# Gathers that wait for their own tile's slots, an activation table loaded ahead, and a last tile in two halves

## The chip, the cores and the metric

The kernel runs on one core of a Trainium2 chip. The metric is the device time of one execution in microseconds (us). The engines work side by side and meet at semaphores: PE multiplies matrices, DVE, ACT and POOL work elementwise, SP, ACT and POOL issue DMAs.

## The reference

Two residual layers, each an attention and a feed-forward part, over x of 32 batches of 100 tokens of 256 values (3,200 tokens, 25 tiles of 128):

```
x = x + tanh(g_xattn[0]) * softmax_attention(layernorm(x), ctx, ctx)      # with low-rank additions to Q, K, V
x = x + tanh(g_ffn[0])   * experts(layernorm(x))                          # 8 experts, hidden 1024
x = x + tanh(g_xattn[1]) * linear_attention(layernorm(x), ctx, ctx)       # no softmax
x = x + tanh(g_ffn[1])   * quantized_ffn(layernorm(x))                    # 256 -> 1024 -> 256, gelu
```

Each token is served by one expert, the one with the higher number among its two best scores (in the expert loop the later one overwrites the earlier one). The quantized part rounds every row to 127 steps of its own largest value, so between its two matrix products it needs the maximum over a row of 1024.

The kernel numbers the experts the other way round. On the inputs of this case the router sends 400, 508, 862, 649, 393, 324, 64 and 0 tokens to the kernel's experts 0 to 7.

## The kernel before

There are three stages, each a loop in software pipeline on all engines.

Stage 1 (33 steps) is the softmax attention, a batch a step, and with it the router.

Stage 2 works through 32 slots of up to 128 tokens, one expert each. Slots 0 to 7 are planned early from the first 15 tiles; the rest is planned (`plan_b` on DVE, its pieces filled in between the copies of the first steps) when all tiles are routed. A slot holds tokens of one expert in the order of their numbers, and the slots go by expert. For slot s POOL gathers the token rows (L541), DVE normalizes them (L1483) and copies the expert's first weights (L1476), PE makes the hidden layer (L814, `h_products`) and the output (L822, `y_products`), ACT applies relu (L1049), DVE adds the bias (L1531), and ACT stores the slot's 128 rows to DRAM (L1041). Slots that no token uses are empty: PE skips their products, at a branch on a register that it loads from the plan (L834, L853), while DVE, ACT and POOL do their part of them all the same. A store counts on one of two semaphores, `y_stored[0]` for even and `y_stored[1]` for odd slots.

Stage 3 (37 steps) takes a tile a step through a pipeline ten steps deep: POOL adds the tile's expert outputs to X by an indirect DMA from the stored slots (`gather`, L579), DVE takes its statistics (L1652, L1622), POOL makes the scale and shift from them (`norm_scale`, `norm_shift`, L584 to L590), ACT normalizes (L1098), PE transposes (L670), and then the linear attention (L879, L889) and the quantized feed-forward part follow: f1 (PE, L937), bias (DVE, L1634), gelu (ACT, L1123), row maximum (DVE, L1604) and two small operations (L1610, L1616), codes (ACT, L1109), transpose (PE, L869), copy (ACT, L1103), f2 (PE, L905), output (DVE, L1600), store.

At the seam between the stages POOL's queue stands in this order: a wait, for each parity, until as many slots are stored as the plan uses (L575, a register load and a wait), gathers of tiles 0 to 3, scale and shift of tiles 0 and 1, gather of tile 4; then, in the step of each later tile t, its gather:

```
for r, s in enumerate(y_stored):
    ge_alone(pool, s, pool.value_load(used[0:1, r:r + 1], min_val=16 * 12, max_val=16 * SLOTS // 2))
...
for t in range(4):
    gather(t)
for t in range(2):
    norm_scale(t)
    norm_shift(t)
gather(4)
```

A gather of tile t also waits until that of tile t - 2 has landed. `ge_alone` is a wait in an instruction of its own (L321). `keep_busy` (L628) is a number of matmuls whose result nobody reads.

Of the kernel before, what the change touches and what calls it, by code (L numbers as in the profile page):

```python
# [8 lines left out]
I32 = mybir.dt.int32  # L9
# [66 lines left out]
def flamingo_kernel(nc, x, xT_in, ctx_pack, small, w_qk, w_vo, low, gate, w1m, b1m, w2m, b2m, w1l, b1l, w2l, b2l, gamma, beta, out):  # L76
# [8 lines left out]
    with ExitStack() as stack:  # L85
# [95 lines left out]
        used_f = sb("used_f", [1, 4])  # L181
        used = sb("used", [1, 2 + E], I32)
# [173 lines left out]

        block = stack.enter_context(nc.Block())

        @block.sync
        def _(sp):  # L360
# [95 lines left out]
            for b in range(RING3):  # L456
                if b == 0 or behind_ctx[b] > behind_ctx[b - 1]:
                    at_end = sp.value_load(used[0:1, 2 + behind_ctx[b]:3 + behind_ctx[b]], min_val=CA, max_val=SLOTS)
                    ge_alone(sp, h1_done, at_end)
                load_ctx3(b)  # L460
            at_end = sp.value_load(used[0:1, 2 + B1_LAST:3 + B1_LAST], min_val=CA, max_val=SLOTS)
# [17 lines left out]
        def _(pool):  # L479
# [94 lines left out]
            for r, s in enumerate(y_stored):  # L574
                ge_alone(pool, s, pool.value_load(used[0:1, r:r + 1], min_val=16 * 12, max_val=16 * SLOTS // 2))  # L575
# [16 lines left out]
            for t in range(4):  # L592
                gather(t)
# [3 lines left out]
            gather(4)  # L597
            for step in range(STEPS3):
# [10 lines left out]
                if (t := tile_at(step, 0)) is not None and t >= 5:  # L609
                    gather(t)  # L610
# [12 lines left out]
        def _(pe):  # L623
# [201 lines left out]
            def step2(g, j):  # L825
# [72 lines left out]
            for step in range(STEPS3):  # L898
                if step in (NT + 5, NT + 6):
                    keep_busy(14, 1)  # L900
                if (t := tile_at(step, 7)) is not None:
                    pe.wait_ge(hqT_ready, t + 1)
                    ge(pe, out_ready, t)
                    for c in range(HC):
                        last = mm(PS[:, 7, 0:D], hqT[:, c, :], w2q[:, c, :], start=(c == 0), stop=(c == HC - 1))  # L905
# [5 lines left out]
                if (t := tile_at(step, 6)) is not None:  # L911
                    pe.wait_ge(hq_ready, t + 1)
                    ge(pe, hqT_ready, t)
                    turn_codes(6, hq, HC).then_inc(th_done, 1)
# [17 lines left out]
                if (t := tile_at(step, 4)) is not None:  # L932
# [6 lines left out]
                    last.then_inc(f1_done, 1)  # L939
# [9 lines left out]
        def _(act):  # L949
# [109 lines left out]
            steps(act, step2, 2, SLOTS, ends=1, head=2)  # L1059

# [21 lines left out]
            for step in range(STEPS3):  # L1082
# [17 lines left out]
                if (t := tile_at(step, 6)) is not None:  # L1100
                    act.wait_ge(th_done, t + 1)
                    ge(act, f2_done, t)
                    nc.scalar.activation(flat(hqT[:, :, :]), bank_h(6, HC * P),  # L1103
                                         ACT.Identity, bias=code_zero[:, :]).then_inc(hqT_ready, 1)
                batches(step, 2)
                if (t := tile_at(step, 5)) is not None:
                    act.wait_ge(h2s_done, t + 1)
                    ge(act, th_done, t)
                    nc.scalar.activation(hq[:, :], hg[:, t % 2, :], ACT.Identity, bias=code_bias[:, :],  # L1109
                                         scale=amh[:, t, 2:3]).then_inc(hq_ready, 1)  # L1110
# [9 lines left out]
                if (t := tile_at(step, 4)) is not None:  # L1120
                    act.wait_ge(hb_ready, t + 1)
                    ge(act, hq_ready, t - 1)
                    nc.scalar.activation(hg[:, t % 2, :], hb[:, :], ACT.Gelu).then_inc(gelu_done, 1)  # L1123

        @block.vector
        def _(dve):
# [204 lines left out]
            def plan_b(piece):  # L1331
# [70 lines left out]
                elif piece == 31:  # L1402
                    ins = v.tensor_scalar(used_f[0:1, 0:1], bcum[0:1, E - 1:E], 0.5, CA / 2 - 0.25, ALU.mult, ALU.add)
                elif piece == 32:
                    ins = v.tensor_scalar(used_f[0:1, 1:2], used_f[0:1, 0:1], MAGIC, MAGIC, ALU.add, ALU.subtract)
                elif piece == 33:
                    ins = v.tensor_scalar(used[0:1, 1:2], used_f[0:1, 1:2], 16.0, None, ALU.mult)
                elif piece == 34:
                    ins = v.tensor_scalar(used_f[0:1, 2:3], used_f[0:1, 1:2], -16.0, 16.0 * CA, ALU.mult, ALU.add)
                elif piece == 35:  # L1410
# [299 lines left out]
```

## Time and profile before

| what | us |
|---|---|
| runs of the kernel | 584.0, 590.66, 590.54; median 590.54 |
| the profiled execution | 584.24 |
| its span, first to last instruction | 582.5 |
| stage 3, from the first transpose of a tile (401.4) to the end | 181.1 |

Times in the rows below are of the profiled execution, from the start of its span. The columns of each view are told where it first stands. L numbers are lines of the kernel before. A row of a chain of waits is work, a DMA, or "issue" (time in which nothing that the profile shows was waited for); PEq, POOLq and so on are the sequencers of the engines.

### The profile page before, as it was taken

What the parts mean: (1) busy time and instruction counts of PE and PEld (TensorE: products, weight loads), DVE (VectorE), ACT (ScalarE), POOL (GpSimd) and SP (SyncE); (2) the same over time, 40 slices, a digit from 0 to 9 for tenths busy, and PEclk for the clock granted to TensorE, in tenths of its full rate; (3) what the DMA queues carried; (4) which work ended last, traced back from release to release, by engine and by line L of the source; (5) the groups of instructions that cost most, each with busy time, mean ns of one, the idle gap of its engine ahead of it and who ended that gap; (6) DMA issues with size and microseconds to landing.
All of it is one profiled execution on the core that took longest, in us unless ns stands there. A gap on an engine that the chain in (4) does not pass through costs nothing.

```text
span 582.5 us, 13297 instructions
## 1 busy us (share of the span) xinstructions
PE 550.3 (94%) x4186; PEld 487.6 (84%) x4187; DVE 350.8 (60%) x1082; ACT 303.9 (52%) x801; POOL 196.8 (34%) x381
## 2 busy tenths in 40 slices
PE   8989999999999999999999999966889999999987
PEld 6868888887888889999999999956778888887855
DVE  3665655567766753333333333343489999998984
ACT  2334554554422333333333333344499999988975
POOL 3112211111342111111111111128577777776340
PEclk8999999999999999999999999986999999999989
DMA  8996699886228918222131212143766767761001
GB/s 309 422 371 220 240 278 353 273 268 209 95 70 319 367 44 330 59 90 89 49 128 36 89 36 89 38 175 64 225 166 164 224 172 206 209 189 40 29 20 37
DMA packets 33010, 98.89 MB, mean 170 GB/s; under 512 B 3849, under 2 KB 20144, under 8 KB 30016
## 3 DMA queue, kind: packets, MB, share of 16 engines
q1 hardware_dynamic: 22896, 86.41, 43.1%
q0 software_dynamic: 5264, 7.53, 6.8%
q10 hardware_dynamic: 4800, 4.31, 2.2%
q8 instruction: 28, 0.46, 0.3%
q14 instruction: 22, 0.18, 0.1%
HBM read 85.21 MB, written 13.02 MB: 169 GB/s over the span
## 4 chain that ended last, share of the span: by engine, by line
PE 78%; DVE 7%; DMA 6%; ACT 4%; issue 3%; POOL 1%; DVEq 1%; ACTq 0%; POOLq 0%; SPq 0%
PE PS L822 16%; PE PS L814 16%; PE PS L720 6%; PE PS L889 6%; PE PS L700 6%; PE PS L879 6%; PE PS L937 3%; PE PS L731 3%; PE PS L691 3%; PE PS L905 2%; DMA out<-W2A 2%; PE PS L869 2%; PE PS L670 2%; PE PS L733 1%; PE PS L709 1%
## 5 line engine op out<-in xcount | busy, mean ns | idle before, releaser
L1049 ACT ACTIVATE WK<-PS,WK 128x128 f32<-128x128 f32 x256 | 72.4, 370 | 145.6 <-PE PS L814 103.5
L814 PEld LDWEIGHTS PS<-WK 128*128 128x128 f32 x928 | 107.2, 192 | 3.1 <-issue 2.2
L814 PE MATMUL PS<-WK 128*128 128x128 f32 x928 | 109.0, 276 | 0.2 <-DVE WK L1476 0.2
L822 PE MATMUL PS<-W2A,WK 128*128 x464 | 105.5, 380 | 2.3 <-issue 1.4
L822 PEld LDWEIGHTS PS<-W2A,WK 128*128 128x128 f32 x464 | 85.9, 190 | 14.2 <-issue 3.7
L951 ACT ACTIVATE WK<-PS 128x200 f32<-128x200 f32 (+2 forms) x162 | 50.7, 340 | 81.7 <-PE PS L709 37.9
L1476 DVE COPY WK<-W1A 128x512 f32 x128 | 49.5, 430 | 36.9 <-PE PS L814 33.1
L1531 DVE SCALAR_TENSOR_TENSOR WK<-PS,tg,b_bc 128x256 f32<-128x256 f32 x32 | 15.5, 484 | 76.0 <-PE PS L822 71.2
L889 PE MATMUL PS<-W2A,W1A 128*128 128x100 f32 (+1 forms) x384 | 49.0, 278 | 0.7 <-ACT W2A L951 0.7
L889 PEld LDWEIGHTS PS<-W2A,W1A 128*128 128x128 f32 (+1 forms) x384 | 46.6, 194 | 2.9 <-ACT W2A L951 1.2
L539 POOL COPY idx_c<-tok_u 128x1 uint32 (+1 forms) x24 | 4.4, 181 | 127.3 <-DVE WK L1483 118.9
L879 PE MATMUL PS<-W2A,W1A 128*128 128x100 f32 (+1 forms) x384 | 46.0, 270 | 1.4 <-ACT W2A L951 1.4
L879 PEld LDWEIGHTS PS<-W2A,W1A 128*128 128x128 f32 (+1 forms) x384 | 43.8, 186 | 3.5 <-ACT W2A L951 2.4
L579 POOL DMA_INDIRECT X<-slot_outputs,pos_u x25 | 41.4, 1656 | 13.6 <-issue 12.3
L951 ACT ACTIVATE W2A<-PS 128x200 f32<-128x200 f32 (+2 forms) x130 | 35.8, 326 | 15.2 <-PE PS L879 8.5
L554 POOL TENSOR_TENSOR ve<-X,eps_t 128x1 f32<-128x1 f32 x25 | 4.8, 194 | 99.0 <-DVE X L1585 99.0
L1634 DVE SCALAR_TENSOR_TENSOR W2A<-PS,inv,W2A 128x1024 f32<-128x1024 f32 x25 | 32.0, 1282 | 6.5 <-PE PS L937 6.3
L1543 DVE TENSOR_REDUCE negmax<-PS 100x1 f32<-100x361 f32 x32 | 17.0, 531 | 31.2 <-PE PS L700 31.2
L1109 ACT ACTIVATE W2A<-W2A,code_bias,rt 128x1024 f32<-128x1024 f32 x25 | 31.1, 1243 | 1.8 <-DVE rt L1616 1.8
L1604 DVE TENSOR_REDUCE rt<-W2A 128x1 f32<-128x1024 f32 x25 | 30.2, 1210 | 2.6 <-ACT W2A L1123 2.6
L720 PE MATMUL PS<-WK,W2A 128*128 128x100 f32 (+1 forms) x240 | 31.0, 279 | 0.1
L937 PE MATMUL PS<-w1q,W2A 128*128 128x512 bf16 x100 | 26.6, 390 | 2.8 <-ACT W2A L1093 2.7
(263 smaller groups left out, 1045.7 us busy)
## 6 DMA issues: line engine op xcount, KB each, us to landing
W1A<-in_ctx_pack SPq DMA_DIRECT2D x44, 745.0 KB, 4.6
W2A<-in_ctx_pack SPq DMA_DIRECT2D x20, 745.0 KB, 5.8
W1A<-in_w1m SPq DMA_DIRECT2D x8, 1024.0 KB, 9.5
W2A<-in_w2m SPq DMA_DIRECT2D x8, 1024.0 KB, 10.5
slot_outputs<-WK ACTq DMA_DIRECT2D x32, 128.0 KB
out<-W2A SPq DMA_DIRECT2D x25, 128.0 KB
token_rows<-X SPq DMA_DIRECT2D x2, 1290.0 KB, 9.8
token_rows<-X SPq DMA_DIRECT2D x3, 645.0 KB, 8.3
```

Of the source, the lines that this page charges most:

```text
L579: gp.indirect_dma_start(X[:, t, 0:D], None, y_dram, bass.IndirectOffsetOnAxis(pos_u[:, t:t + 1], 0), compute_op=ALU.add).then_inc(yg_in[t ...
L700: last = mm(PS[0:S, SB[b % 2], 0:SK], qT[:, k, at0:at0 + S], ring1[b % RING][:, k * SK:(k + 1) * SK], start=(k == 0), stop=(k == KC - 1))
L720: last = mm(PS[:, 4, c * S:(c + 1) * S], ring1[b % RING][0:kn, at0:at0 + P], pT[0:kn, b % 2, k, :], start=(k == 0), stop=(k == 2))
L814: last = mm(PS[:, half, c * P:(c + 1) * P], w1s[k][:, cols], xsT[:, k, :], start=(k == 0), stop=(k == KC - 1))
L822: last = mm(PS[:, 4, 0:D], hT[:, c, :], W2[:, e, c, :], start=(c == 0), stop=(c == HC - 1))
L879: last = mm(PS[0:kn, 1, k * S:(k + 1) * S], ring3[b % RING3][:, c * SK + k0:c * SK + k0 + kn], xn3T[:, c, at0:at0 + S], start=(c == 0), st ...
L889: last = mm(PS[:, 2, c * S:(c + 1) * S], ring3[b % RING3][0:kn, at0:at0 + P], s1T[b % 2][0:kn, k, :], start=(k == 0), stop=(k == 2))
L937: last = mm(PS[:, 4 + half, :], xqT[:, k, :], w1q[:, k, half * 512:(half + 1) * 512], start=(k == 0), stop=(k == KC - 1))
L951: return nc.scalar.activation(dst, src, ACT.Copy, **kw)
L1049: last = nc.scalar.activation(hT[:, n, :], PS[:, half, c * P:(c + 1) * P], ACT.Relu, bias=b1s[:, r, n:n + 1])
L1476: last = v.tensor_copy(w1s[k][:, cols], W1[:, e, k, cols])
L1634: v.scalar_tensor_tensor(hb[:, :], flat(PS[:, 4:6, :]), inv1[:, t:t + 1], b1_bc, ALU.mult, ALU.add).then_inc(hb_ready, 1)
```

## The change

**Waits of the gathers.** The plan now holds for each tile the highest slot that serves it: PE transposes the table of slots (two transposes, in steps 6 and 7 of stage 2), DVE takes the maximum over a tile's tokens and turns it into a count of pairs of slots, slot // 2 + 1, times 16. Gathers 0 to 5 each load their tile's count and wait until both semaphores have reached it; after scale and shift of tiles 0 and 1, POOL waits for the maximum over all tiles. Gathers 4 and 5 stand ahead of the first `norm_scale`, and each later gather one step earlier than before. Five one-element operations of the old plan go.

**Table.** ACT runs a gelu on one column at the end of stage 2, with nothing waiting for it.

**Last tile.** For tile 24, f1 to f2 go in two halves of 512 columns, each with its own count; the two row maxima are joined by one more operation. The `keep_busy` before its f2 goes from 14 to 4 matmuls.

**Small moves.** The multiplication of `gb2_bc` goes from the seam into step 4 of stage 3. In stage 2 PE loads the second register of a slot inside the branch, so not for an empty slot.

```
-            for r, s in enumerate(y_stored):
-                ge_alone(pool, s, pool.value_load(used[0:1, r:r + 1], min_val=16 * 12, max_val=16 * SLOTS // 2))
+            pool.wait_ge(plan_seq, SEQ_B + 6)
+
+            def rows_stored_for(t):
+                pairs = pool.value_load(used[0:1, t:t + 1], min_val=16, max_val=16 * SLOTS // 2)
+                for s in y_stored:
+                    ge_alone(pool, s, pairs)
...
-            for t in range(4):
+            for t in range(6):
+                rows_stored_for(t)
                 gather(t)
             for t in range(2):
                 norm_scale(t)
                 norm_shift(t)
-            gather(4)
+            rows_stored_for(NT)
...
-                if (t := tile_at(step, 0)) is not None and t >= 5:
+                if (t := tile_at(step, -1)) is not None and t >= 6:
                     gather(t)
...
                 if isinstance(g, int) and 2 * g + j == 6:
+                    pe.wait_ge(place_ready, NT // U)
+                    nc.tensor.transpose(PS[0:NT, 3, 64:64 + P], slot_f[:, 0:NT], ident)
                     invert_plan(3, 0, NT, CB)
+                if isinstance(g, int) and 2 * g + j == 7:
+                    pe.wait_ge(plan_seq, SEQ_B + 2)
+                    nc.tensor.transpose(PS[0:1, 3, 200:200 + NT], slot_f[0:NT, 0:1], ident[0:NT, 0:NT]).then_inc(inv_done, 1)
...
-                        e = pe.value_load(expert_of[0:1, bass.ds(s, 1)], min_val=0, max_val=E - 1)
                         with pe.If(expert < E):
+                            e = pe.value_load(expert_of[0:1, bass.ds(s, 1)], min_val=0, max_val=E - 1)
                             y_products(s, e)
...
-                if step in (NT + 5, NT + 6):
+                if step == NT + 5:
                     keep_busy(14, 1)
+                if step == NT + 6:
+                    keep_busy(4, 1)
...
             steps(act, step2, 2, SLOTS, ends=1, head=2)
+            nc.scalar.activation(ebias[:, 0:1], nhalf[:, :], ACT.Gelu)
...
-                    nc.scalar.activation(hg[:, t % 2, :], hb[:, :], ACT.Gelu).then_inc(gelu_done, 1)
+                    for n, cols in enumerate(halves_of(t)):
+                        act.wait_ge(hb_ready, t + 1 + n)
+                        nc.scalar.activation(hg[:, t % 2, cols], hb[:, cols], ACT.Gelu).then_inc(gelu_done, 1)
...
+            def last_slots():
+                v.tensor_reduce(slot_f[0:NT, 0:1], PS[0:NT, 3, 64:64 + P], AX, ALU.max).then_inc(plan_seq, 1)
+
+            def gather_waits():
+                row = used_f[0:1, 0:NT]
+                dve.wait_ge(inv_done, 3)
+                v.tensor_scalar(row, PS[0:1, 3, 200:200 + NT], 0.5, -0.25, ALU.mult, ALU.add).then_inc(plan_seq, 1)
+                dve.wait_ge(plan_seq, SEQ_B + 3)
+                v.tensor_scalar(row, row, MAGIC, MAGIC, ALU.add, ALU.subtract).then_inc(plan_seq, 1)
+                dve.wait_ge(plan_seq, SEQ_B + 4)
+                v.tensor_reduce(used_f[0:1, NT:NT + 1], row, AX, ALU.max).then_inc(plan_seq, 1)
+                dve.wait_ge(plan_seq, SEQ_B + 5)
+                v.tensor_scalar(used[0:1, 0:NT + 1], used_f[0:1, :], 16.0, 16.0, ALU.mult, ALU.add).then_inc(plan_seq, 1)
...
-            dve.wait_ge(bc_in, 16 * 3)
-            v.tensor_scalar(gb2_bc, gb2_bc, tg[:, 3:4], None, ALU.mult).then_inc(gb2_seq, 1)
-
             for step in range(STEPS3):
+                if step == 4:
+                    dve.wait_ge(bc_in, 16 * 3)
+                    v.tensor_scalar(gb2_bc, gb2_bc, tg[:, 3:4], None, ALU.mult).then_inc(gb2_seq, 1)
...
-                    v.tensor_reduce(amh[:, t, 0:1], hg[:, t % 2, :], AX, ALU.max, apply_absolute_value=True).then_inc(amh_done, 1)
+                    for n, cols in enumerate(halves_of(t)):
+                        dve.wait_ge(gelu_done, t + 1 + n)
+                        v.tensor_reduce(amh[:, t, 2 * n:2 * n + 1], hg[:, t % 2, cols], AX, ALU.max, apply_absolute_value=True).then_inc(amh_done, 1)
+                    if t == NT - 1:
+                        dve.wait_ge(amh_done, t + 2)
+                        v.tensor_tensor(amh[:, t, 0:1], amh[:, t, 0:1], amh[:, t, 2:3], ALU.max).then_inc(amh_done, 1)
```

The bias (L1634), the codes (L1109), the transposes (L869), the copy (L1103) and the two products of tile 24 are cut in halves in the same way.

On POOL, at the seam, the queue of the kernel before runs from the register loads for the two waits to the first scale (in these rows TENSOR_LOAD and ISA are the register load, DMA with X<-slot_outputs is a gather, and yg_in is the landing of a gather).

```order
L575 TENSOR_LOAD used
L575 ISA x2
L575 TENSOR_LOAD used [waits y_stored0]
L575 ISA x2
L579 DMA X<-slot_outputs,pos_u 128x256 [waits y_stored1]
L579 DMA X<-slot_outputs,pos_u 128x256
L579 DMA X<-slot_outputs,pos_u 128x256 [waits yg_in0]
L579 DMA X<-slot_outputs,pos_u 128x256 [waits yg_in1]
L584 TENSOR_TENSOR ve<-mv,eps_t 128x1 [waits mv3_ready]
```

The same place of the kernel changed, from the third gather on.

```order
L586 DMA X<-slot_outputs,pos_u 128x256 [waits y_stored0,y_stored1,yg_in0]
L580 TENSOR_LOAD used
L580 ISA x2
L586 DMA X<-slot_outputs,pos_u 128x256 [waits y_stored0,y_stored1,yg_in1]
L580 TENSOR_LOAD used
L580 ISA x2
L586 DMA X<-slot_outputs,pos_u 128x256 [waits y_stored0,y_stored1,yg_in0]
L580 TENSOR_LOAD used
L580 ISA x2
L586 DMA X<-slot_outputs,pos_u 128x256 [waits y_stored0,y_stored1,yg_in1]
L591 TENSOR_TENSOR ve<-mv,eps_t 128x1 [waits mv3_ready]
```

Six gathers stand ahead of the first scale where four stood, each behind a register load and behind both counts of stores.

On ACT, the end of the kernel changed: the last tile's gelu, codes and copies (the copy of 1024 between them is tile 23's).

```order
L1158 ACTIVATE W2A<-W2A 128x512 [waits hb_ready,hq_ready]
L1158 ACTIVATE W2A<-W2A 128x512 [waits hb_ready]
L1135 ACTIVATE W2A<-PS,code_zero 128x1024 [waits f2_done,th_done]
L1142 ACTIVATE W2A<-W2A,code_bias,rt 128x512 [waits th_done,h2s_done]
L1142 ACTIVATE W2A<-W2A,code_bias,rt 128x512
L1132 ACTIVATE W2A<-PS,code_zero 128x512 [waits th_done,f2_done]
L1132 ACTIVATE W2A<-PS,code_zero 128x512 [waits th_done]
```

Each of gelu, codes and copy was one instruction of 1024 for this tile.

## Rows read from the trace of the kernel before

**Rows 1.** Page, costliest groups: count | busy us, mean ns | idle before

```profile
L822 PE MATMUL PS<-W2A,WK 128*128 x464 | 105.5, 380 | 2.3 <-issue 1.4
```

**Rows 2.** Busy time by stretch: PE, PEld, DVE, ACT, POOL, granted clock, DMA

```profile
200.00:350.00 150.00, 149.25 (x1038) 138.95 (x1038) 58.47 (x166) 52.08 (x185) 24.93 (x41) 1.00 0.30 103
...
395.00:405.00 10.00, 7.17 (x62) 6.56 (x63) 3.09 (x10) 4.38 (x14) 8.06 (x14) 0.67 0.43 75
...
450.00:550.00 100.00, 96.47 (x883) 85.86 (x882) 91.40 (x234) 91.05 (x175) 71.68 (x137) 1.00 0.58 156
```

**Rows 3.** Chain that ended last, at the seam: start, duration, what

```profile
388.19 1.72 DMA slot_outputs<-WK
...
390.02 0.30 POOLq L575
...
390.62 0.80 issue
...
393.48 4.23 DMA X<-slot_outputs,pos_u
...
400.77 0.61 ACT W2A L1098
```

**Rows 4.** Timeline of ACT at the seam: the store of slot 29

```profile
391.83 0.34 ACTq L1041 DMA_DIRECT2D slot_outputs<-WK  x1
```

**Rows 5.** Timeline of DVE: slot 29's output, and the first wait of stage 3

```profile
391.18 0.48 DVE L1531 SCALAR_TENSOR_TENSOR WK<-PS,tg,b_bc 128x256 f32<-128x256 f32 x1 [0.22 <-issue]
...
412.44 0.48 DVE L1607 SCALAR_TENSOR_TENSOR X<-PS,tg,X 128x256 f32<-128x256 f32 x1 [6.06 <-PE PS L929]
```

**Rows 6.** Timeline of POOL at the seam

```profile
382.16 1.02 POOL L541 DMA_INDIRECT MN<-token_rows,idx_c  x1 [0.79 <-POOL idx_c L539]
391.42 1.75 POOL L579 DMA_INDIRECT X<-slot_outputs,pos_u  x1 [8.25 <-issue]
393.48 1.71 POOL L579 DMA_INDIRECT X<-slot_outputs,pos_u  x1 [0.30 <-issue]
...
397.97 1.53 POOL L579 DMA_INDIRECT X<-slot_outputs,pos_u  x1 [0.69 <-DMA X<-slot_outputs,pos_u]
```

**Rows 7.** Line 575's register loads: count, ns min/median/max, first and last start

```profile
L575 POOLq TENSOR_LOAD <-used x2: 299/408/517, 382.1 to 390.0; - x2
```

**Rows 8.** Timeline of ACT around the first gelu

```profile
421.32 0.66 ACT L951 ACTIVATE W2A<-PS 128x256 f32<-128x256 f32 x2
422.00 1.28 ACT L1123 ACT_TABLE_LOAD   x1
```

**Rows 9.** Chain that ended last, the last tile

```profile
570.72 0.88 PE PS L937 x4
...
571.62 1.29 DVE W2A L1634
...
572.93 1.07 ACT W2A L1123
...
574.02 1.23 DVE rt L1604
...
575.28 0.16 DVE rt L1610
...
575.66 1.25 ACT W2A L1109
...
576.96 0.64 PE PS L869 x8
...
577.62 1.12 ACT W2A L1103
...
578.79 1.06 PE PS L905 x8
```

**Rows 10.** Groups by line and shape, 450 to 550 us: 256 columns

```profile
L1643 DVE TENSOR_REDUCE rt<-W2A 128x1 f32<-128x256 f32 x16 | 6.7, 420 | 0.5
...
L1086 ACT ACTIVATE W2A<-W2A,code_bias,rt 128x256 f32<-128x256 f32 x15 | 9.1, 609 | 0.9 <-DVE rt L1649 0.9
```

More of the change, by code:

```diff
@@ L180, in flamingo_kernel @@
         last_of = sb("last_of", [1, SLOTS], I32)
-        used_f = sb("used_f", [1, 4])
-        used = sb("used", [1, 2 + E], I32)
+        used_f = sb("used_f", [1, NT + 1])
+        used = sb("used", [1, NT + 1 + E], I32)
         id_b = sb("id_b", [P, SLOTS])
@@ L904, in _ @@
                     for c in range(HC):
+                        if t == NT - 1 and c == HC // 2:
+                            pe.wait_ge(hqT_ready, t + 2)
                         last = mm(PS[:, 7, 0:D], hqT[:, c, :], w2q[:, c, :], start=(c == 0), stop=(c == HC - 1))
@@ L938, in _ @@
                                       start=(k == 0), stop=(k == KC - 1))
-                    last.then_inc(f1_done, 1)
+                        if half == 1 or t == NT - 1:
+                            last.then_inc(f1_done, 1)
                 batches(step, 3)
@@ L1102, in _ @@
                     ge(act, f2_done, t)
-                    nc.scalar.activation(flat(hqT[:, :, :]), bank_h(6, HC * P),
-                                         ACT.Identity, bias=code_zero[:, :]).then_inc(hqT_ready, 1)
+                    if t == NT - 1:
+                        for half, bk in enumerate((6, 3)):
+                            act.wait_ge(th_done, t + 1 + half)
+                            cols = slice(half * HC // 2, (half + 1) * HC // 2)
+                            nc.scalar.activation(flat(hqT[:, cols, :]), bank_h(bk, HC // 2 * P),
+                                                 ACT.Identity, bias=code_zero[:, :]).then_inc(hqT_ready, 1)
+                    else:
+                        nc.scalar.activation(flat(hqT[:, :, :]), bank_h(6, HC * P),
+                                             ACT.Identity, bias=code_zero[:, :]).then_inc(hqT_ready, 1)
                 batches(step, 2)
@@ L1108, in _ @@
                     ge(act, th_done, t)
-                    nc.scalar.activation(hq[:, :], hg[:, t % 2, :], ACT.Identity, bias=code_bias[:, :],
-                                         scale=amh[:, t, 2:3]).then_inc(hq_ready, 1)
+                    for cols in halves_of(t):
+                        nc.scalar.activation(hq[:, cols], hg[:, t % 2, cols], ACT.Identity, bias=code_bias[:, :],
+                                             scale=amh[:, t, 2:3]).then_inc(hq_ready, 1)
                 batches(step, 3)
@@ L1519, in step2 @@
                     tokens_b()
+                    last_slots()
+                if isinstance(g, int) and 2 * g + j == 8:
+                    gather_waits()
                 if before:
@@ L1633, in _ @@
                     ge(dve, gelu_done, t)
-                    v.scalar_tensor_tensor(hb[:, :], flat(PS[:, 4:6, :]), inv1[:, t:t + 1],
-                                           b1_bc, ALU.mult, ALU.add).then_inc(hb_ready, 1)
+                    for n, cols in enumerate(halves_of(t)):
+                        dve.wait_ge(f1_done, t + 1 + n)
+                        v.scalar_tensor_tensor(hb[:, cols], flat(PS[:, 4:6, :])[:, cols], inv1[:, t:t + 1],
+                                               b1_bc[:, cols], ALU.mult, ALU.add).then_inc(hb_ready, 1)
                 if (t := tile_at(step, 5)) is not None:
```

36 lines of the change are left out of this document (17 added, 19 removed).

## Prediction

> **What bounds the kernel now.** I read the groups of the page first, then busy time by stretch, then the chain of waits where the stretches show a hole, and at last the timelines of the engines that meet there.
>
> The output products of stage 2 stand 464 times, 16 a slot, so 29 slots are used: 0 to 28 [rows 1]. The token counts give the same: rounded up to 128, the eight experts take 4, 4, 7, 6, 4, 3, 1 and 0 slots. Slots 29 to 31 are empty.
>
> By stretch, PE is full in stage 2 (149.25 of 150 us) and nearly so in stage 3 (96.47 of 100), and between the two stages there is a hole: 7.17 of 10 us busy from 395 to 405, much of that filler matmuls, at a granted clock of 0.67, a mix of 1.2 and 2.4 GHz [rows 2]. What lengthens the hole lengthens the program, since the stages on both sides have no slack to give back.
>
> The chain through the hole is a single file [rows 3]: slot 28 is stored (issued 388.19, landed 1.72 later), POOL loads a register, issues gathers, and a gather takes 4.23 from its issue to its landing; scale and shift follow, and the first normalization of ACT starts at 400.77. The second thing that counts is the last tile, where every step waits for the one before.
>
> **The change part by part.**
>
> *Which slot a gather waits for.* Slots go by expert, so the last used slot, 28, holds the 64 tokens of expert 6. Routing the inputs of the case, 22 of the 25 tiles have at least one token there; the others are tiles 5, 17 and 21, with highest slots 25, 26 and 27. Tiles 0 to 4 all need slot 28, and tile 5 stands behind them in the queue. So no gather can start earlier: this part removes nothing.
>
> It adds a wait instead. The count is in pairs: slot 28 gives 28 // 2 + 1 = 15 pairs, and both parities must reach 15, so slot 29, which is empty, must be stored too. Before, the odd parity had to reach 14. The store of slot 29 is issued at 391.83 [rows 4], and by the 1.72 of slot 28's it lands at 393.55. It follows DVE's output of slot 29 at 391.18, which waited for no other engine [rows 5], so the register load that PE saves on empty slots does not bring it forward. The register is loaded long before, so what is left from the landing to the gather is 0.04 for two waits and the 0.80 of issue that stood ahead of the first gather before [rows 3]. It starts at 393.55 + 0.04 + 0.80 = 394.39 instead of 391.42 [rows 6]: **+3.0**.
>
> *Two more gathers ahead of the first scale.* A gather waits for the one two before it: 4.23 of flight and 0.26 to the next start. The rows show 393.48 to 397.97 for two, 4.49 [rows 6]. Gathers 4 and 5 add that once: **+4.5**. Behind them on POOL's queue wait scale and shift of tile 0, for those ACT's normalization, and for that PE with all of stage 3. The lower bound is two issues without waiting for a landing, 2 x (1.71 + 0.30) = 4.0. The register loads of each gather I cost at nothing: the first of line 575's two loads began at 382.1 [rows 7], while the indirect DMA of 382.16 was still to run for 1.02 [rows 6], so POOL's sequencer works ahead of a DMA that is being made. If it does not, each gather pays from 390.02 to 391.42, 1.40, behind the 1.71 of the one ahead: 3.1 a gather instead of 2.24, and over five of them 4.3 more.
>
> The Trainium skill (DMA: Bandwidth & Descriptors, Anatomy of one DMA — SWDGE (gpsimd) path) fits a transfer from POOL as 2.0 us plus bytes over 436 GB/s, 2.3 us for the 128 KB here; the 4.23 of rows 3 is nearly twice that, so the trace decides. By the Trainium skill a gather would have landed before the next but one is issued, and the two would cost the 4.0 above, 0.5 less in the sum. The same section says that DMA engines do not wait on semaphores, the issuing sequencer does, so a gather that waits holds up all of POOL's queue, which speaks against this change; the trace agrees, with the fourth gather, at 397.97, released by a landing [rows 6].
>
> *Clock.* PE will stand idle longer ahead of stage 3 than before. A granted clock of 0.67 over 395 to 405 [rows 2] is 6.6 us at half, which would cost 3.3 if all of it lay on PE's work; part of it already does. I take 0, and half of that, 1.7, as the bound on each side.
>
> *Table.* The load takes 1.28, and starts at 422.00 when ACT's last copy ends at 421.98 [rows 8]; the first gelu is in the chain. The dummy gelu loads it in the hole, where ACT has nothing to do. What is late next is the normalized codes of the following tile, queued on ACT behind the gelu, and they move with it. **-1.2**, between 0 (PE finds another wait) and -1.3.
>
> The Trainium skill (ScalarE: Activation LUTs, What ACT_TABLE_LOAD costs) counts 1.28 for the load and 1.38 for a drain with each switch, 2.66 in all. In rows 8 no pause stands ahead of the load; by the Trainium skill the table would save 1.4 more.
>
> *Last tile.* The chain of rows 9 is one instruction at a time. Half of a row of 1024 costs more than half: DVE's maximum takes 0.42 for 256 columns and 1.23 for 1024, so 0.68 for 512; ACT's codes take 0.61 and 1.25, so 0.82 [rows 9, 10]. By the same slopes the bias takes 0.75, the gelu 0.65, the copy 0.70. The first half of f1 is there 0.44 sooner, at 571.16. Then bias 571.18 to 571.93 and to 572.68; second gelu 572.70 to 573.35; second maximum 573.38 to 574.06; joining, as the small operation of 0.16, to 574.24; the two small operations as before; codes 574.64 to 575.46 and to 576.28; second transpose to 576.65; second copy, behind the first, to 577.67; second half of f2 (0.53) to 578.25. Before, it ended at 579.85: -1.6. Successive ACT instructions overlap a little: **-1.7**, between -1.0 and -2.2. The shorter filler stays under the copy.
>
> *The rest.* Two transposes by PE in stage 2, which is full: **+0.2**. Their waits come late: what DVE has to do for the second ends a step (7 us) ahead. DVE's five new operations replace five, under a full PE. The `gb2_bc` multiplication falls into DVE's wait of 6.06 ahead of 412.44 [rows 5]: 0. Gathers a step earlier change no order inside a step of POOL: 0.
>
> *Sum.* +3.0 + 4.5 - 1.2 - 1.7 + 0.2 = +4.8. The profiled execution took 584.24, with a span of 582.5; so it would take 589.0. It stands with the lowest of the runs shown, 584.0; the others are 590.54 and 590.66, and nothing in one profile tells them apart. I base the forecast on the mean of all four, 587.4: 592.2, in round numbers **592**. On the median, 590.54, it would be 595.3.
>
> **The rivals.**
>
> *The seam gets shorter* (the other side). If the first six tiles need no late slot, their gathers run under slots 26 to 28 and land before 391. Then tile 0 waits only for the empty slots. The first of them takes 3.64 (store to store, 388.19 to 391.83), three at that rate last until 399.1, and the whole way from the first gather to the first normalization is 9.35; so between 1.7 and 9.35 goes, and I take the middle, 5.5: -5.5 - 1.2 - 1.7 + 0.2 = -8.2, or 579. It wins from the point where tiles 0 to 4 all have a highest slot of 27 or lower and the pairs end at 14. Against it stand 29 used slots in the trace [rows 1] and the 64 tokens spread over the tiles. For it stands only that my routing could differ from the kernel's.
>
> *The register loads do not run ahead.* Then the seam takes 4.3 more, and PE's longer pause 1.7: +10.8, or 598. For it: after a register load and a wait, 0.80 passed before the gather [rows 3]. Against: rows 7.
>
> *The delay is absorbed.* The six tiles are all there when stage 3 starts, so its first steps could run faster and catch up: -1.2 - 1.7 + 0.2 = -2.7, or 584.7. Against it: what DVE waits for in the first steps, until 412.44, is a transpose of PE [rows 5] and no gather, so the first steps run at PE's pace already.
>
> *The table load hides more than its row.* If ACT's queue also runs dry around the load, 1.3 more goes: 590.7. Against: ACT's copy ends 0.02 ahead of it [rows 8]. This is what the Trainium skill's section on the table load (ScalarE: Activation LUTs) would give.
>
> **How the numbers follow.** The forecast has 0.62, the shorter seam 0.08, serial loads 0.14, the absorbed delay 0.10, the larger table load 0.06. The range: the forecast's own terms span +2 to +8, on bases from 584 to 590.6, and serial loads reach +10.8 on the mean; 585 to 600 leaves out most of the shorter seam and an edge of the absorbed delay. A difference of 2% (about what a measurement of this kernel can tell from no change) is 11.7: faster by that needs more than the shorter seam gives, 0.04; slower by that needs serial loads on the higher base, 0.09; within it, 0.87.
>
> **What would show it.** In the profile of the changed kernel: POOL's first gather starts some 6.2 after the store of slot 28 is issued and less than 1 after slot 29's lands, not 3.2 after slot 28's issue; six gathers follow at 2.2 each (3.1 if the loads are serial); ACT's first normalization comes 20 after that issue, not 12.6. ACT has a table load in the hole and none at the first gelu. From f1 of the last tile to the end of f2 it takes some 7.5 instead of 9.1. The forecast is wrong if the first gather starts before slot 28 is stored, if the seam grows while stage 3 shrinks by as much, or if PE's granted clock stays at half well into stage 3.

## The result, and the profile after

| | median us | runs | lowest to highest |
|---|---|---|---|
| kernel before | 587.50 | 20 | 583.25 to 593.38 |
| kernel changed | 590.52 | 20 | 588.17 to 596.02 |

The ratio is 1.0072 with a 95% interval from 1.005 to 1.0095: the changed kernel is slower by 2.9 to 5.6 us, 4.2 in the middle, which is within 2%. The ratio leaves out runs in a slower state of the chip, so it is not the quotient of the two medians of all runs, which is 1.0051 or 3.0 us. The profiled execution took 591.51, with a span of 589.7.

Two profiled executions cannot be compared by their spans here. DVE's output of slot 0, ahead of which the change does nothing, starts at 180.81 in the profile of before and at 184.59 in that of after. So distances are compared, from one instruction to a later one of the same execution.

The page of after has the seam where it was, in slices 27 and 28, and deeper. The rows are busy tenths of the two engines and PE's granted clock.

```profile
PE   9989999999999999999999999963999999999977
...
POOL 3020410101332112111111111107478778777431
PEclk9998999999999999999999999995899999999999
```

The stages on both sides are as full as before. Busy time by stretch (columns as in [rows 2]; the last three are PE's granted clock, the share of the DMA engines and GB/s):

```profile
200.00:350.00 150.00, 149.21 (x1047) 138.96 (x1046) 59.76 (x170) 51.58 (x182) 24.80 (x41) 1.00 0.32 112
395.00:405.00 10.00, 4.19 (x34) 3.54 (x34) 4.62 (x14) 6.40 (x20) 5.16 (x4) 0.55 0.32 66
405.00:415.00 10.00, 3.27 (x21) 2.96 (x19) 1.81 (x6) 1.48 (x3) 7.83 (x14) 0.50 0.41 54
...
450.00:550.00 100.00, 97.74 (x906) 87.96 (x904) 92.34 (x240) 92.55 (x181) 73.63 (x140) 1.00 0.63 172
```

PE is busy 4.19 and 3.27 of ten us in two stretches of the seam; before it was 7.17 in one [rows 2].

*The wait.* ACT's timeline has the stores of slots 28 and 29, which answer to [rows 3] and [rows 4]; the table load now comes behind the last of the four stores, and the first normalization has waited 8.49 for POOL:

```profile
392.30 0.34 ACTq L1065 DMA_DIRECT2D slot_outputs<-WK  x1
...
395.93 0.34 ACTq L1065 DMA_DIRECT2D slot_outputs<-WK  x1
...
401.33 1.28 ACT L1084 ACT_TABLE_LOAD   x1
402.63 0.20 ACT L1084 ACTIVATE ebias<-nhalf 128x1 f32<-128x1 f32 x1
411.32 0.60 ACT L1123 ACTIVATE W2A<-X,nb,rs 128x256 f32<-128x256 f32 x1 [8.49 <-POOL nb L597]
```

POOL's timeline answers to [rows 6]:

```profile
398.47 1.59 POOL L586 DMA_INDIRECT X<-slot_outputs,pos_u  x1 [11.20 <-DMA slot_outputs<-WK]
400.37 1.55 POOL L586 DMA_INDIRECT X<-slot_outputs,pos_u  x1 [0.30 <-DMA slot_outputs<-WK]
402.68 1.53 POOL L586 DMA_INDIRECT X<-slot_outputs,pos_u  x1 [0.76 <-DMA X<-slot_outputs,pos_u]
404.52 1.53 POOL L586 DMA_INDIRECT X<-slot_outputs,pos_u  x1 [0.30 <-issue]
406.67 1.53 POOL L586 DMA_INDIRECT X<-slot_outputs,pos_u  x1 [0.62 <-DMA X<-slot_outputs,pos_u]
408.52 1.53 POOL L586 DMA_INDIRECT X<-slot_outputs,pos_u  x1 [0.31 <-DMA X<-slot_outputs,pos_u]
409.51 0.76 POOL L591 TENSOR_TENSOR ve<-mv,eps_t 128x1 f32<-128x1 f32 x1
```

The first gather starts 6.17 after the store of slot 28 is issued (392.30) and 2.54 after that of slot 29 (395.93), and POOL had been idle 11.20 for it. Six gathers follow, each with a register load ahead of it; every other one stands only 0.30 behind the one before, which is the gap of two gathers with no load between them in [rows 6]. So the loads run ahead, one for each gather. (The releaser of the second gather, a store, is inferred, and the gap of 0.30 shows that it held nothing up.)

The distances at the seam and behind it, in us, each from start to start (the end is that of the span):

| | before | after | difference |
|---|---|---|---|
| DVE's output of slot 28 to the first gather | 3.88 | 6.83 | +2.95 |
| first gather to the first normalization | 9.34 | 12.85 | +3.51 |
| first normalization to the first bias | 18.95 | 19.27 | +0.32 |
| first bias to the second | 7.83 | 6.41 | -1.42 |
| second bias to that of tile 24 | 144.07 | 142.65 | -1.42 |
| bias of tile 24 to the end | 10.88 | 10.03 | -0.85 |

In stage 2, from slot 0's output to slot 28's, it is 206.73 and 207.06, +0.33. The fifth row is hardly an effect of the change: in the twelve profiled executions of this study it lies between 142.65 and 144.07, and the kernel before with one wait made longer, whose stage 3 is that of before, has 143.00, while the kernel with the old seam, whose stage 3 is in the main that of after, has 143.87. The last row is a little more than it seems, since the first half's bias starts sooner: from f1 of tile 24 (PE's timeline: 570.55, and 578.92 after) to its output by DVE (579.87 and 587.06) it takes 9.32 and 8.14, -1.2.

### The profile page after: what moved, and what is told of

Its sections match the earlier page's. It is cut to its first block, busy times and chain, and to the rows that moved or that the text cites. A ratio compares the mean times of both kernels' runs of the same rounds, so it can differ in the third digit from the quotient of the medians.

```text
span 589.7 us, 13357 instructions
## 1 busy us (share of the span) xinstructions
PE 554.7 (94%) x4178; PEld 491.5 (83%) x4179; DVE 351.0 (60%) x1085; ACT 305.8 (52%) x805; POOL 196.1 (33%) x381
## 4 chain that ended last, share of the span: by engine, by line
PE 79%; DVE 6%; DMA 4%; ACT 4%; issue 4%; DVEq 1%; POOL 1%; ACTq 0%; POOLq 0%; SPq 0%
PE PS L830 16%; PE PS L822 16%; PE PS L728 6%; PE PS L902 6%; PE PS L708 6%; PE PS L892 6%; PE PS L739 3%; PE PS L699 3%; PE PS L960 3%; PE PS L922 3%; PE PS L882 2%; PE PS L678 2%; PE PS L717 1%; PE PS L741 1%; DMA token_scales<-rows_t 1%
## 5 line engine op out<-in xcount | busy, mean ns | idle before, releaser
L1683 DVE SCALAR_TENSOR_TENSOR W2A<-PS,inv,W2A 128x1024 f32<-128x1024 f32 (+1 forms) x26 | 32.2, 1240 | 7.7 <-PE PS L960 7.7
L1142 ACT ACTIVATE W2A<-W2A,code_bias,rt 128x1024 f32<-128x1024 f32 (+1 forms) x26 | 31.4, 1213 | 0.5 <-DVE rt L1663 0.4
L1648 DVE TENSOR_REDUCE rt<-W2A 128x1 f32<-128x1024 f32 (+1 forms) x26 | 30.3, 1169 | 0.5 <-ACT W2A L1158 0.4
```

Source lines behind the costliest of these rows:

```text
L1683: v.scalar_tensor_tensor(hb[:, cols], flat(PS[:, 4:6, :])[:, cols], inv1[:, t:t + 1], b1_bc[:, cols], ALU.mult, ALU.add).then_inc(hb_ready, 1)
```

## The experiments

Nine kernels ran, one of them twice. Each large term of the sum was undone in the changed kernel, or put into the kernel before alone. Ratios are to the kernel before, with the 95% interval. First the changed kernel with its seam altered, in four ways.

**The exact count.** Each parity gets its own count, so the odd one needs 14 stores and not 15; the six gathers stay.

```
-                pairs = pool.value_load(used[0:1, t:t + 1], min_val=16, max_val=16 * SLOTS // 2)
-                for s in y_stored:
-                    ge_alone(pool, s, pairs)
+                evens = pool.value_load(used[0:1, t:t + 1], min_val=16, max_val=16 * SLOTS // 2)
+                odds = pool.value_load(odd[0:1, t:t + 1], min_val=16, max_val=16 * SLOTS // 2)
+                for s, n in zip(y_stored, (evens, odds)):
+                    ge_alone(pool, s, n)
...
```

Four more operations on DVE make the odd counts.

> The changed kernel, with a count of its own for each parity, so that no gather waits for the empty slot 29 (two register loads a gather instead of one). If the pair count costs the 3.0 us that the sum gave it, the first gather starts 3 to 3.5 after DVE's output of slot 28 instead of 6.83, and the kernel is 3 to 3.5 faster than the changed one, about 1 slower than before (ratio 1.002). If the register loads stand in line with the gathers, the gathers follow at 3.5 or more instead of 2.0, and most of that is lost again. If the seam is absorbed by stage 3, nothing changes (ratio 1.007).

Measured: 1.0039 (1.0013 to 1.0065). The first gather comes 3.31 after slot 28's output, 3.5 sooner than in the changed kernel, but the normalization only 2.6 sooner, since the way from the first gather to it is 13.74 and not 12.85. The gathers start as early as before again, and each now has two register loads ahead of it. By the ratios the kernel is 1.9 us faster than the changed one, though the two intervals overlap, and it is still slower than before: the two added gathers have to go as well.

**Four gathers, then scale and shift.** The wait for slot 29 stays.

```
-            for t in range(6):
+            for t in range(4):
...
+            for t in range(4, 6):
+                rows_stored_for(t)
+                gather(t)
```

> The changed kernel, with four gathers instead of six ahead of the first scale. If the two gathers cost what the trace after shows (3.5 by the longer way from the first gather to the first normalization, 12.85 instead of 9.35), it is 3.5 faster than the changed kernel, about 0.5 slower than before (ratio 1.001); the 4.5 of the forecast would give ratio 0.999. From DVE's output of slot 28 to ACT's first normalization 16 instead of 19.7. If the delay is absorbed: ratio 1.007.

Measured: 1.0017 (0.9989 to 1.0044). The first normalization comes 15.57 after slot 28's output instead of 19.68, so 4.1 goes with the two gathers; 0.8 of it is lost on the way to the first bias (20.06), where PE's granted clock is 0.67 from 405 to 415, a mix of 1.2 and 2.4 GHz.

**The old seam.** One exact wait for all used slots, with both of its registers loaded ahead of it; then four gathers, two scales and shifts, and the fifth gather; later gathers in their own step again (`tile_at(step, 0)`). The table load, the halves of the last tile and the rest of the change stay.

> The changed kernel with the old order at the seam: one exact wait for all used slots, four gathers, two scales, then the fifth; table, tail and small moves stay. Sum of what is left: -1.3 (table) - 1.7 (tail) + 0.2 (transposes) - 0.7 (registers are loaded before the wait ends): -3.5 against before, ratio 0.994. If table and tail gave nothing: ratio 1.000, and the changed kernel's loss would have to be only the difference of the seams.

Measured: 0.9932 (0.9894 to 0.9969): faster than both kernels, than the one before by 1.8 to 6.2 us, as expected. From slot 28's output to the first normalization it takes 12.34.

**Two gathers, then scale and shift of tile 0.** As the old seam, but only gathers 0 and 1 ahead of the first scale.

```
rows_stored_for(NT)
gather(0)
gather(1)
norm_scale(0)
norm_shift(0)
gather(2)
norm_scale(1)
norm_shift(1)
gather(3)
gather(4)
```

> As the run before it, but with two gathers ahead of the first scale, the third behind it, and the fourth behind the second scale. If POOL's queue at the seam goes into the end one for one, the first normalization comes 10 to 11 after DVE's output of slot 28 instead of 13.2 before and 19.7 changed, and the kernel is 2 to 3 faster than the run before it, 6 faster than before (ratio 0.990). If the later gathers then come late and stage 3 waits for them, nothing of this is left (ratio 0.994).

Measured: 0.9946 (0.991 to 0.9982), no measurable difference from the old seam; the 0.990 of a queue that goes into the end one for one is missed. Of two gathers' 4 us the seam gave back 1.0 (11.34). DVE's timeline shows what is late next:

```profile
396.55 0.48 DVE L1586 SCALAR_TENSOR_TENSOR WK<-PS,tg,b_bc 128x256 f32<-128x256 f32 x1
397.80 0.48 DVE L1586 SCALAR_TENSOR_TENSOR WK<-PS,tg,b_bc 128x256 f32<-128x256 f32 x1 [0.76 <-PEq L876]
398.20 0.42 DVE L1714 BATCH_NORM_STATS2 st<-X 128x6 f32<-128x256 f32 x1
```

The statistics of tile 0 stand on DVE behind the outputs of the empty slots 30 and 31, the last of which waits for PE's sequencer. Gather 0 started at 393.08 and took 4.0 to land, so its data are there at 397.1, 1.1 before the statistics. With fewer gathers in the way, the gather's own flight and then the empty slots hold the seam; no run takes the empty slots away, so their part is argued from these rows.

Next, the two other parts undone in the changed kernel.

**The last tile whole.** One row of 1024 and a filler (`keep_busy`) of 14 again.

```
-            return [slice(0, HID // 2), slice(HID // 2, HID)] if t == NT - 1 else [slice(0, HID)]
+            return [slice(0, HID // 2), slice(HID // 2, HID)] if t == NT else [slice(0, HID)]
...
-                    keep_busy(4, 1)
+                    keep_busy(14, 1)
...
```

The other conditions on tile 24 go in the same way.

> The changed kernel, with the last tile whole again (one row of 1024, filler of 14). If the halves of the last tile are worth what the two profiles show (from f1 of tile 24 to its output 9.32 us before, 8.14 after), this kernel takes 1.2 us longer than the changed one, 1.7 by the prediction's working: its way from the last tile's f1 to the end is 9.3 again, and its time over that of the kernel before is 1.009 to 1.010. If the halves bring nothing to the end (the output's store hides it, or another chain ends last), the way from the bias of tile 24 to the end stays at 10.0 and the ratio at 1.007.

Measured: 1.0097 (1.0064 to 1.013). From f1 of tile 24 (577.91) to its output (587.48) it takes 9.57, where the kernel before has 9.32 and the changed one 8.14, so the halves are worth 1.2 to 1.4. The ratio is 0.0025 above that of the changed kernel, 1.5 us, which agrees, though the two intervals overlap.

**The table at the first gelu.** The gelu on one column is left out.

```
-            nc.scalar.activation(ebias[:, 0:1], nhalf[:, :], ACT.Gelu)
```

> The changed kernel without the gelu on one column at the end of stage 2, so that the table is loaded at the first gelu of stage 3 again. If the table costs its row and little more, the distance from the first bias to the second goes back from 6.41 to 7.7 to 7.9 us, and the kernel takes 1.3 to 1.4 us longer than the changed one: 1.009 to 1.010 of the kernel before. If the skill's drain of 1.38 comes on top (the rival), that distance is 9.1 and the ratio 1.012. If the delay is absorbed behind it, the distance from the first normalization to the end stays as in the changed kernel (178.4) and the ratio at 1.007.

Measured: 1.011 (1.0074 to 1.0145). The distance from the first bias to the second is 7.83, as before: 1.42 for the load, and no drain of 1.38 on top. The ratio is 0.6 us above what was expected. Its interval holds the expected value, but the rival's 1.012 too, so it is the distance that parts them.

Last, single costs put into the kernel before.

**Slot 29 alone.** The odd slots must be stored as often as the even ones; four gathers, as before.

```
-                ge_alone(pool, s, pool.value_load(used[0:1, r:r + 1], min_val=16 * 12, max_val=16 * SLOTS // 2))
+                ge_alone(pool, s, pool.value_load(used[0:1, 0:1], min_val=16 * 12, max_val=16 * SLOTS // 2))
```

> The kernel before, with one change: the odd slots must be stored as often as the even ones, so that its first gather waits for the empty slot 29 too; order and number of the gathers stay. If the count in pairs costs what the prediction says, the first gather starts 6.8 to 6.9 us after DVE's output of slot 28 instead of 3.9, and the whole kernel takes 3.0 us longer than before: a ratio of 1.005. If the later gathers then run clear of the last stores, as they did in the changed kernel, four gathers to the first normalization take 8.7 instead of 9.3 and the ratio is 1.004. If a later start is absorbed in stage 3, the ratio is 1.000.

Measured: 1.0012 (0.9986 to 1.0039), less than expected, though its profile has the first gather 6.84 after slot 28's output and the normalization 8.80 later. The gathers do not run clear of the last stores in it, as its expectation has it: the first two start at 398.13 and 400.02, the stores of slots 30 and 31 are issued at 398.32 and 400.48 (in the changed kernel 398.47 and 400.37, with stores at 398.68 and 400.20). The ratio left the price of this wait open between 0 and 2.3 us, so it ran once more, beside a longer wait:

> The kernel that waits for slot 29 alone once more, beside the one that waits for all 32 slots. By distances in its profile the first normalization comes 2.4 us later than before and the end 2.8 later; the time that was measured, 1.0012 with an interval up to 1.0039, is less than that. If the wait passes to the end one for one, this comparison gives 1.004 to 1.005; if half is made good in stage 3, 1.002.

Measured: 1.0052 (1.0014 to 1.009). The two intervals have 1.0014 to 1.0039 in common, 0.8 to 2.3 us.

**All 32 slots.** The same wait, made longer.

```
-                ge_alone(pool, s, pool.value_load(used[0:1, r:r + 1], min_val=16 * 12, max_val=16 * SLOTS // 2))
+                pool.wait_ge(s, 16 * SLOTS // 2)
```

> The kernel before, with one change: the first gather waits until all 32 slots are stored, the three empty ones too. This is the wait for slot 29 made longer. In the profile of before DVE's output of slot 31 starts at 396.22, 8.68 us after that of slot 28, so the first gather starts 12.0 to 12.6 us after slot 28's output instead of 3.9, the first normalization comes 20.6 to 21.2 after it instead of 13.2, and the kernel takes 7.4 to 8.0 us longer, with up to 1 more at the half clock: a ratio of 1.0125 to 1.0155. If stage 3 made good what the gathers are late, 1.000; if it made good half of it, as the time of the kernel that waits for slot 29 alone could be read, 1.005 to 1.007.

Measured: 1.0152 (1.0102 to 1.0201), 8.9 us, with 6.0 to 11.8 in the interval. The first gather comes 11.79 after slot 28's output, 7.9 later than before. The four gathers take 0.5 less, and in the profiled execution 1.7 goes between the first two biases (last section). The rivals that stage 3 makes good all or half of the delay fall.

**Six gathers alone.** Gathers 4 and 5 ahead of the first scale, later ones a step earlier; the exact wait of before.

```
-            for t in range(4):
+            for t in range(6):
...
-            gather(4)
...
-                if (t := tile_at(step, 0)) is not None and t >= 5:
+                if (t := tile_at(step, -1)) is not None and t >= 6:
```

> The kernel before, with one change: six gathers ahead of the first scale and each later gather a step earlier; its exact wait for the used slots stays. If two more gathers cost their place in POOL's queue (the prediction: 4.5), the first gather starts 3.9 after slot 28's output as before, the first normalization comes 13.1 to 13.9 after the first gather instead of 9.3 (13.74 in the kernel with the exact count, whose register loads are more), and the kernel takes 3.8 to 4.5 us longer: a ratio of 1.0065 to 1.0075. If only the two starts count, without a landing (the lower bound), 4.0; if the tiles that are there early are caught up on in the first steps, 1.000 to 1.003.

Measured: 1.0081 (1.0036 to 1.0127). Its POOL timeline:

```profile
391.02 1.75 POOL L579 DMA_INDIRECT X<-slot_outputs,pos_u  x1 [8.25 <-issue]
...
397.53 1.53 POOL L579 DMA_INDIRECT X<-slot_outputs,pos_u  x1 [0.72 <-DMA X<-slot_outputs,pos_u]
399.76 1.53 POOL L579 DMA_INDIRECT X<-slot_outputs,pos_u  x1 [0.70 <-DMA X<-slot_outputs,pos_u]
401.60 1.53 POOL L579 DMA_INDIRECT X<-slot_outputs,pos_u  x1 [0.31 <-DMA X<-slot_outputs,pos_u]
402.57 0.78 POOL L584 TENSOR_TENSOR ve<-mv,eps_t 128x1 f32<-128x1 f32 x1
```

The two gathers stand between 397.53 and 401.60, 4.07, with no register load near them, and the scale behind them is late by about as much.

All kernels side by side, by distances (us): A from slot 28's output to the first gather, B from there to the first normalization, C from there to the end, then the sum against that of before (194.96), and the ratio of the times in us of 586.

| kernel | A | B | C | sum, against before | by the ratio |
|---|---|---|---|---|---|
| before | 3.88 | 9.34 | 181.74 | | |
| changed | 6.83 | 12.85 | 178.36 | +3.1 | +4.2 |
| exact count | 3.31 | 13.74 | 178.49 | +0.6 | +2.3 |
| four gathers | 6.84 | 8.74 | 179.73 | +0.4 | +1.0 |
| old seam | 3.31 | 9.03 | 179.34 | -3.3 | -4.0 |
| two gathers | 3.31 | 8.03 | 178.47 | -5.2 | -3.2 |
| last tile whole | 6.84 | 13.00 | 180.49 | +5.4 | +5.7 |
| late table | 6.84 | 12.88 | 180.73 | +5.5 | +6.4 |
| slot 29 alone | 6.84 | 8.80 | 182.11 | +2.8 | +0.7 |
| again | 6.83 | 8.76 | 181.63 | +2.3 | +3.0 |
| all 32 slots | 11.79 | 8.81 | 183.31 | +8.9 | +8.9 |
| six gathers | 3.88 | 13.38 | 182.02 | +4.3 | +4.7 |

One profiled execution and the ratio of many agree within 2.1 us in every row; the seven kernels from "changed" to "late table" have +0.2 to +0.4 in stage 2 besides, by their two transposes.

## Why the prediction was right, point by point

The forecast, 592.0, lies 1.5 above the median of 590.52, and its sum of +4.8 within the 2.9 to 5.6 that the ratio gives. Term by term:

*Which slot a gather waits for: +3.0, measured +2.95.* The mechanism stands: the first gather waits for slot 29, which nothing needs. Undone alone in the changed kernel, A falls by 3.5, of which 0.57 is more than the prediction had (last section). That a later gather ends the program later is shown by the wait for all 32 slots (7.9 later, 6.0 to 11.8 longer). The wait for slot 29 alone costs less than its 2.95, since the gathers behind it then take 0.54 less (below): 2.3 and 2.8 by the distances of two executions, 0.7 and 3.0 by two ratios.

*Two more gathers: +4.5, measured +3.5.* The mechanism stands; the term was mis-sized, for two reasons that the runs part. Two gathers cost 4.0: B is 13.38 with six gathers and 9.34 with four under the exact wait, +4.04, and 12.85 and 8.80 under the wait for slot 29, +4.05. The step that failed is "the rows show 393.48 to 397.97 for two, 4.49": that pair is the second and the fourth gather of the seam, and the two added ones come behind them, where two take 4.07 (397.53 to 401.60 above) and, after, 4.00 (404.52 to 408.52). The other 0.54 is what the first four gain by a later start: they take 9.34 when the first starts behind slot 28's store, and 8.76 to 8.81 when it starts behind slot 29's or behind all 32, in three profiled executions. POOL's timeline has the first two gathers of the kernel that waits for slot 29 and of the one that waits for all 32:

```profile
398.13 1.59 POOL L579 DMA_INDIRECT X<-slot_outputs,pos_u  x1 [11.21 <-DMA slot_outputs<-WK]
400.02 1.55 POOL L579 DMA_INDIRECT X<-slot_outputs,pos_u  x1 [0.30 <-issue]
```

```profile
401.76 1.59 POOL L579 DMA_INDIRECT X<-slot_outputs,pos_u  x1 [16.16 <-DMA slot_outputs<-WK]
403.66 1.55 POOL L579 DMA_INDIRECT X<-slot_outputs,pos_u  x1 [0.30 <-issue]
```

Before, these two took 1.75 and 1.71 [rows 6]. Of the 0.54, 0.16 is the first gather's own time on POOL, and most of the rest the flight of the second, 4.23 before [rows 3] and 3.85 behind slot 29. The stores of the empty slots 30 and 31 are not the cause: they run beside the first pair of rows here and not beside the second, and both kernels have the same B (8.80 and 8.81). What slows the early gathers stays open. In the chain of after the flight of the fourth gather is 3.74:

```profile
404.17 0.29 POOLq L580
404.52 3.74 DMA X<-slot_outputs,pos_u
...
408.52 1.53 POOL X L586
...
411.32 0.61 ACT W2A L1123
```

So the two prices of the seam are not independent: 2.95 + 4.05 - 0.54 = 6.46, where the prediction added 3.0 + 4.5 = 7.5. The fit of the Trainium skill (DMA: Bandwidth & Descriptors, Anatomy of one DMA — SWDGE (gpsimd) path), 2.3 us for such a transfer, does not hold here: the flight of 3.74 began 4.3 after the last store was issued (400.20), and the fifth gather waited for a landing. The 4.0 that the prediction worked out by it is near the measured 4.05, but by luck: two starts without such a wait would take 2 x (1.53 + 0.30) = 3.7 by the rows of after.

*Register loads at nothing.* Right for one load a gather: gaps of 0.30. The rival of serial loads falls with them. Where each gather has two loads, in the kernel with the exact count, B is 13.74 against 13.38 with none, and the sixth gather stands 0.79 behind the fifth, with no DMA that it waits for, where it stands 0.31 behind it in the other two; so two loads do not quite fit.

*Clock: 0, measured +0.32.* PE has the half clock (0.50) in the whole of 396 to 416 and 0.98 in the next ten us:

```profile
396.00:416.00 20.00, 8.46 (x58) 7.50 (x58) 5.64 (x18) 7.61 (x22) 13.95 (x18) 0.50 0.36 60
416.00:426.00 10.00, 9.16 (x85) 8.54 (x85) 1.98 (x6) 4.32 (x14) 2.36 (x6) 0.98 0.53 166
```

For more than half of these 20 us PE waits, so it costs little. The +0.32 is the way from the first normalization to the first bias, which takes 18.95 to 20.06 in all the profiled executions of this study but one (18.76), within the bound of 1.7. No run sets the clock alone, so that the 0.32 is the clock's is argued, not shown.

*Table: -1.2, measured -1.42.* The rival of the larger load, 2.66 by the Trainium skill (ScalarE: Activation LUTs, What ACT_TABLE_LOAD costs), falls by the distance: 6.41 with the load ahead, 7.83 without.

*Last tile: -1.7, measured -1.2.* Mis-sized. The steps of DVE came as worked out, 0.64 for a maximum of 512; the step that failed is the first gelu. The prediction let it start when the bias of the first half is there. ACT was not free then. Its timeline:

```profile
579.72 1.24 ACT L1142 ACTIVATE W2A<-W2A,code_bias,rt 128x1024 f32<-128x1024 f32 x1
580.85 1.15 ACT L1158 ACTIVATE W2A<-W2A 128x512 f32<-128x512 f32 x2
...
583.48 1.52 ACT L1142 ACTIVATE W2A<-W2A,code_bias,rt 128x512 f32<-128x512 f32 x2 [0.39 <-DVE rt L1663]
585.09 1.27 ACT L1132 ACTIVATE W2A<-PS,code_zero 128x512 bf16<-128x512 f16 x2
```

and DVE's, with the two biases:

```profile
579.66 1.41 DVE L1683 SCALAR_TENSOR_TENSOR W2A<-PS,inv,W2A 128x512 f32<-128x512 f32 x2 [0.64 <-PE PS L960]
```

The first bias is ready some 0.7 after 579.66, at 580.4, and the codes of tile 23 keep ACT until 580.85, so most of the head start of the first half is eaten there. The second bias is there at 581.07, and the second gelu ends at 582.00, where a gelu of a half takes 0.64 in the chain: 0.3 late. Another 0.1 is the first half of f1: the bias starts 0.74 after f1 instead of 1.07, 0.33 sooner and not 0.44. In the kernel before, the codes of tile 23 ran from 571.34 to 572.58 and the bias of the whole row was there at 572.91 [rows 9], so they were done in time and the chain does not show them.

*Transposes in stage 2: +0.2, measured +0.33*, and it stands at 206.94 to 207.14 in every profiled execution that has them and at 206.58 to 206.73 in every one that has not.

Together: 2.95 + 3.51 + 0.33 + 0.32 - 1.42 - 1.2 = +4.5. With the fifth row of the table above, whose -1.42 is left out as no effect of the change, the two profiled executions differ by +3.4. The two mis-sized terms had opposite signs (1.0 too much at the seam, 0.5 too much taken off at the end, and 0.1 to 0.3 in three small ones), so the sum came out nearer than its terms, and that is luck.

*The rivals.* The shorter seam falls with the first gather, which starts behind slots 28 and 29 in the changed kernel and 3.31 behind slot 28's output with the exact count, so tile 0 needs slot 28, as the routing said. The absorbed delay falls too: C is 3.4 shorter, and table and last tile are 2.6 of that, the varying fifth row of the table above most of the rest. The base was the wider unknown: it was taken as the mean of four times, two near 584 and two near 590.6, 587.4, and the median of twenty is 587.5. That four times gave it so closely is luck as well.

## What to carry to other kernels

A finer wait gains nothing where the last producer serves every consumer, and a count that is rounded up to pairs can wait for a producer that serves none: route the real data through the plan before changing the wait. Everything issued ahead of the first consumer on an in-order queue delays it by its full price as long as the queue is what the consumer waits for: two gathers more cost 4.0, two fewer gave back 1.0. When a chain of waits is to be shortened, look at what else its engines have queued: work that is just done in time stands in no chain. Keep the parts of a change apart: here two worked (the table load in a pause, halves of a last tile), and with the old order of the seam and both counts loaded ahead of its wait they give 0.9932 of the time before, instead of 1.0072.

## What the runs showed of the hardware

*A register load between two waits costs the gather.* Before, POOL loads the odd count behind its wait for the even one, and the first gather stands 3.88 behind slot 28's output. With both counts loaded ahead it stands at 3.31, in three kernels, with the same store as the last one awaited: 0.57 less. The store of slot 28 is then followed by the gather with this row in the timeline of POOL (the old seam):

```profile
395.15 1.67 POOL L588 DMA_INDIRECT X<-slot_outputs,pos_u  x1 [7.68 <-DMA slot_outputs<-WK]
```

It was [8.25 <-issue] before [rows 6].

*A pause of 1.8 us can cost the clock of the work behind it.* Where the table load stays at the first gelu, PE waits 1.83 us there, and in two of the six profiled executions that have it so the granted clock fell towards half within the 4 us behind the pause. Busy time by stretch of the kernel that waits for all 32 slots (columns as in [rows 2]):

```profile
433.00:435.00 2.00, 0.29 (x4) 0.29 (x5) 0.80 (x1) 1.87 (x4) 0.37 (x2) 1.00 0.89 149
435.00:437.00 2.00, 2.00 (x14) 2.00 (x13) 2.00 (x8) 0.96 (x2) 0.69 (x2) 0.61 0.76 283
437.00:439.00 2.00, 2.00 (x8) 0.96 (x8) 0.01 (x1) 1.61 (x3) 1.66 (x5) 0.54 0.03 12
439.00:441.00 2.00, 2.00 (x20) 2.00 (x19) 1.97 (x2) 1.04 (x2) 2.00 (x3) 1.00 0.00 0
```

PE was busy 0.29 of the two us of the pause, and then 4 us without a gap at 0.61 and 0.54, a mix of 2.4 and 1.2 GHz. From the first bias to the second it took 9.50 here, and 8.70 in the first run of the kernel with slot 29 alone, where it is 7.83 to 7.87 otherwise. So a load at a bad place cost 1.4, or 2.3 to 3.1 in such an execution. What decides between them stays open: in the profile of the kernel before PE was busy 0.17 of the two us of its pause (423 to 425), and the clock stayed at 1.00.
